# Two self-attention passes: output products with the heads side by side, and their sums in a product of their own

### Which function is being tuned?

```python
def split_heads(t):
    return t.reshape(t.shape[:-1] + (N_HEADS, D_HEAD)).swapaxes(-2, -3)
Q = split_heads(Xn @ Wq + bq); K = split_heads(Xn @ Wk + bk); V = split_heads(Xn @ Wv + bv)
scores = jnp.einsum('bhqd,bhkd->bhqk', Q, K) / jnp.sqrt(jnp.float32(D_HEAD))
A = jax.nn.softmax(jnp.where(causal, scores, -jnp.inf), axis=-1)
AV = jnp.einsum('bhqk,bhkd->bhqd', A, V)
AV = AV.swapaxes(-2, -3).reshape(X.shape[:-1] + (D_MODEL,))
return AV @ Wo + bo                       # layer 0: Xn = layernorm of x
x = _layernorm(x + attention(x))          # layer 1: the same without the first norm
```

### What was edited?

Sixteen value columns of each head are laid out in strips of 32, with zeros in the other sixteen, so that the two heads e = 0, 1 of a strip add into one PSUM region: the eight heads of a half stand side by side on 128 partitions. The sums come from further products, the same probabilities times a block that has ones in the sixteen columns of head e: each head's sum stands on the sixteen partitions that hold its output. The ones column, the two copies of ScalarE, turn_out and turn_mixed go. normalize reads both regions of out_ps, takes 1/sum over 128 x 200, multiplies, and writes the projection's operand; it moves in VectorE's order from behind take_max(b + 1, 0) to behind take_max(b, 1), ahead of residual_moments(b - 2).

```diff
@@ -296,7 +298,7 @@
     OUT_ROWS = 32
-    VALUE = HD + 1
+    VALUES = HEADS * OUT_ROWS
     BODY = 4
@@ -317,12 +319,11 @@
         v_raw = mem.sbuf("v_raw", [SEQ, DIM])
-        v_ones = [mem.sbuf(f"v_ones{p}", [SEQ, HEADS * VALUE + OUT_ROWS - VALUE]) for p in range(2)]
+        v_kept = [mem.sbuf(f"v_kept{p}", [SEQ, VALUES]) for p in range(2)]
+        sum_cols = mem.sbuf("sum_cols", [SEQ, 2, OUT_ROWS])
         probs_t = [mem.sbuf(f"probs_t{s}", [SEQ, SLOTS, 2, SEQ]) for s in range(KD)]
-        out_t = mem.sbuf("out_t", [128, 4 * SEQ])
-        inv_sum = mem.sbuf("inv_sum", [SEQ, HEADS])
-        mixed = mem.sbuf("mixed", [SEQ, DIM])
-        mixed_t = mem.sbuf("mixed_t", [128, KD, SEQ])
+        inv_sum = mem.sbuf("inv_sum", [128, KD * SEQ])
+        mixed_t = [mem.sbuf(f"mixed_t{p}", [128, KD, SEQ]) for p in range(2)]
         x_bias = mem.sbuf("x_bias", [SEQ, DIM])
@@ -416,7 +416,10 @@
                 for p in range(2):
-                    chain(nc.gpsimd.memset(v_ones[p][:, :], 1.0))
+                    chain(nc.gpsimd.memset(v_kept[p][:, :], 0.0))
+                chain(nc.gpsimd.memset(sum_cols[:, :, :], 0.0))
+                for e in range(2):
+                    chain(nc.gpsimd.memset(sum_cols[:, e, e * HD:(e + 1) * HD], 1.0))
                 chain(nc.gpsimd.memset(neg_max[0][:, :], 0.0))
@@ -445,9 +448,9 @@
                     nc.gpsimd.tensor_tensor(
-                        out=v_ones[p][:, 0:HEADS * VALUE].rearrange("s (h e) -> s h e", h=HEADS)[:, :, 0:HD],
-                        in0=v_raw[:, :].rearrange("s (h e) -> s h e", h=HEADS),
-                        in1=bias_v[:, :].rearrange("s (h e) -> s h e", h=HEADS), op=ALU.add).then_inc(v_ready, 1)
+                        out=v_kept[p][:, :].rearrange("s (i a d) -> s i a d", i=HALF, a=4)[:, :, 0:4:3, :],
+                        in0=v_raw[:, :].rearrange("s (i e d) -> s i e d", i=HALF, e=2),
+                        in1=bias_v[:, :].rearrange("s (i e d) -> s i e d", i=HALF, e=2), op=ALU.add).then_inc(v_ready, 1)
@@ -540,24 +543,11 @@
-                def copy_out(b):
...
-                def mixed_copy(b):
...
                 def step(b, r, j):
...
                     exponentials(b, 0)
-                    if not number(b) or b >= 1:
-                        copy_out(b - 1)
                     if r % PAIR == 0:
@@ -567,8 +557,6 @@
                         values_copy(b + 1, pair_ps)
-                    if not number(b) or b >= 1:
-                        mixed_copy(b - 1)
                     if r % PAIR == 0 and following:
@@ -611,7 +597,7 @@
                     if r:
-                        after(pe, mixed_t_ready, PAIR * p - 1 if not number(p) or p >= 1 else 0)
+                        after(pe, v_copied, PAIR * p if not number(p) or p >= 1 else 0)
                     else:
@@ -664,44 +650,25 @@
                     if s == 0:
-                        after(pe, out_copied, b)
-                    for half in range(2):
-                        for n in range(SLOTS):
-                            h = HALF * s + SLOTS * half + n
-                            i, e = (SLOTS * half + n) // 2, n % 2
-                            at = (2 * s + half) * SEQ
-                            last = nc.tensor.matmul(out_ps[OUT_ROWS * n:OUT_ROWS * (n + 1), at:at + SEQ],
-                                                    v_ones[p][:, VALUE * h:VALUE * h + OUT_ROWS], probs_t[s][:, i, e, :],
-                                                    start=True, stop=True)
+                        after(pe, mixed_t_ready, b)
+                    for of_sums in range(2):
+                        at = (KD * of_sums + s) * SEQ
+                        for e in range(2):
+                            for i in range(SLOTS):
+                                h = HALF * s + 2 * i + e
+                                left = sum_cols[:, e, :] if of_sums else v_kept[p][:, OUT_ROWS * h:OUT_ROWS * (h + 1)]
+                                last = nc.tensor.matmul(out_ps[OUT_ROWS * i:OUT_ROWS * (i + 1), at:at + SEQ], left,
+                                                        probs_t[s][:, i, e, :], start=(e == 0), stop=(e == 1))
                     last.then_inc(applied, 1)
-                def turn_out(b, r, row):
...
-                def turn_mixed(b):
...
-                def project_out(b, less):
+                def project_out(b, p, less):
...
                     for k in range(KD):
-                        last = nc.tensor.matmul(turn_ps[0:SEQ, 0:DIM], mixed_t[:, k, :], w_sb["wo"][:, k, :],
+                        last = nc.tensor.matmul(turn_ps[0:SEQ, 0:DIM], mixed_t[p][:, k, :], w_sb["wo"][:, k, :],
                                                 start=(k == 0), stop=(k == KD - 1))
@@ -714,7 +681,7 @@
                     if not number(b) or b >= 2:
-                        project_out(b - 2, KD * b + 1)
+                        project_out(b - 2, r % 2, KD * b + 1)
                     scores_for_probs(b, 0, r)
@@ -726,8 +693,6 @@
                     apply(b, 0, r % 2)
-                    if back:
-                        turn_out(b - 1, r % PAIR, b)
                     scores_for_probs(b, 1, r)
@@ -736,8 +701,6 @@
                         project_values(b + 1, 0, p + 1)
-                    if back:
-                        turn_mixed(b - 1)
@@ -749,10 +712,8 @@
                 apply(LAST_ROW, 1, LAST_ROW % 2)
-                project_out(LAST_ROW - 1, UNITS)
-                turn_out(LAST_ROW, 1, LAST_ROW + 1)
-                turn_mixed(LAST_ROW)
-                project_out(LAST_ROW, UNITS)
+                project_out(LAST_ROW - 1, (LAST_ROW - 1) % 2, UNITS)
+                project_out(LAST_ROW, LAST_ROW % 2, UNITS)
@@ -802,14 +763,13 @@
-                def normalize(b):
-                    dve.wait_ge(out_turned, b + 1)
-                    after(dve, mixed_turned, b)
-                    view = wide_ps[0:SEQ, :].rearrange("q (h e) -> q h e", h=HEADS)
-                    chain(nc.vector.reciprocal(inv_sum[:, :].unsqueeze(2), view[:, :, HD:VALUE]))
-                    nc.vector.tensor_tensor(out=mixed[:, :].rearrange("q (h e) -> q h e", h=HEADS), in0=view[:, :, 0:HD],
-                                            in1=inv_sum[:, :].unsqueeze(2).to_broadcast([SEQ, HEADS, HD]),
-                                            op=ALU.mult).then_inc(mixed_ready, 1)
+                def normalize(b, p):
+                    dve.wait_ge(applied, KD * (b + 1))
+                    after(dve, projected, b - 1 if not number(b) or b >= 1 else 0)
+                    chain(nc.vector.reciprocal(inv_sum[:, :], out_ps[:, KD * SEQ:2 * KD * SEQ]))
+                    nc.vector.tensor_tensor(out=mixed_t[p][:, :, :].rearrange("p k s -> p (k s)"),
+                                            in0=out_ps[:, 0:KD * SEQ], in1=inv_sum[:, :],
+                                            op=ALU.mult).then_inc(mixed_t_ready, 1)
@@ -843,6 +803,8 @@
                     take_max(b, 1)
+                    if not number(b) or b >= 1:
+                        normalize(b - 1, (r - 1) % 2)
                     if not number(b) or b >= 2:
@@ -850,8 +812,6 @@
                         take_max(b + 1, 0)
-                    if not number(b) or b >= 1:
-                        normalize(b - 1)
                     if not number(b) or b >= 2:
@@ -889,7 +849,7 @@
                 residual_moments(LAST_ROW - 1)
-                normalize(LAST_ROW)
+                normalize(LAST_ROW, LAST_ROW % 2)
                 scale_rows(LAST_ROW - 1)
```

More of the change, by code:

```diff
@@ L353, in self_attention_pass @@
         past_ready = mem.sem("past_ready")
-        out_copied, out_turned = mem.sem("out_copied"), mem.sem("out_turned")
-        mixed_ready, mixed_turned, mixed_t_ready = mem.sem("mixed_ready"), mem.sem("mixed_turned"), mem.sem("mixed_t_ready")
+        mixed_t_ready = mem.sem("mixed_t_ready")
         projected, x_bias_ready = mem.sem("projected"), mem.sem("x_bias_ready")
@@ L541, in exponentials @@
                                          score_ps[0:SEQ, :, 0:2 * SEQ], ACT.Exp, scale=float(HD) ** -0.5).then_inc(probs_ready, 1)
-                def copy_out(b):
-                    act.wait_ge(applied, KD * (b + 1))
-                    after(act, out_turned, b)
-                    nc.scalar.activation(out_t[:, :], out_ps[:, 0:4 * SEQ], ACT.Copy).then_inc(out_copied, 1)
-                def mixed_copy(b):
[L549 to L552, removed]
                 def step(b, r, j):
@@ L580, in _ @@
                 row_range(act, step)
-                copy_out(LAST_ROW)
-                mixed_copy(LAST_ROW)
             @block.tensor
@@ L676, in apply @@
-                    last.then_inc(applied, 1)
-                def turn_out(b, r, row):
[L680 to L688, removed]
```

### What did one profiled run look like?

The page is one execution under the profiler, slowest core; times in us unless marked ns, Lnnn a source line. Parts: engine busy times, 40 slices in busy tenths (PEclk is TensorE's granted clock), DMA queues, the critical chain, the costliest instruction groups (busy, mean ns, idle before and its releaser), DMA issues. The chain is left out here.

```text
span 3074.3 us, 100395 instructions
## 1 busy us (share of the span) xinstructions
PE 2920.0 (95%) x35373; PEld 2054.7 (67%) x35392; DVE 2124.5 (69%) x3824; ACT 1684.1 (55%) x3378; POOL 1483.4 (48%) x2417
## 2 busy tenths in 40 slices
PE   7999899999989999996999799999999999998998
PEld 5777566666655566565777477777777777776455
DVE  4666477777745555554555589989989989986566
ACT  3555466566511111112555378888888888886443
POOL 3555688888800000001544445555555555553565
PEclk9999899999999999997999799999999999999999
DMA  5000299999840000006000068888888888885010
GB/s 137 1 0 1 75 231 233 241 241 236 237 147 14 14 14 0 9 7 149 12 0 0 4 161 191 190 190 192 188 189 192 188 189 192 190 188 121 30 39 32
DMA packets 207445, 358.59 MB, mean 117 GB/s; under 512 B 36508, under 2 KB 162636, under 8 KB 199644
## 3 DMA queue, kind: packets, MB, share of 16 engines
q1 hardware_dynamic: 206028, 355.90, 47.7%
q10 hardware_dynamic: 1296, 1.12, 0.1%
HBM read 264.72 MB, written 85.07 MB: 114 GB/s over the span
## 5 line engine op out<-in xcount | busy, mean ns | idle before, releaser
L2833 DVE TENSOR_REDUCE cross_part_max<-cross_max_ps 100x2 f32<-100x960 f32 (+1 forms) x768 | 855.1, 1155 | 89.4 <-PE cross_max_ps L2738 46.9
L2650 ACT ACTIVATE cross_probs<-cross_prob_ps 124x400 f32<-124x400 f32 x1536 | 731.2, 502 | 174.8 <-PE cross_prob_ps L2750 122.0
L2750 PE MATMUL cross_prob_ps<-cross_query_op,cross_key_op 108*128 108x100 bf16 x6144 | 525.3, 209 | 7.0 <-issue 3.3
L2750 PEld LDWEIGHTS cross_prob_ps<-cross_query_op,cross_key_op 108*128 108x128 bf16 x6144 | 363.9, 97 | 206.9 <-ACT cross_probs L2650 70.8
L2734 PE MATMUL cross_max_ps<-cross_key_op,cross_query_op 96*100 96x480 bf16 (+1 forms) x1536 | 460.2, 373 | 2.2 <-DVE cross_part_max L2833 2.2
L2768 PE MATMUL cross_out_ps<-cross_probs,cross_values 120*32 120x100 f32 x12288 | 343.9, 252 | 0.0
L1072 ACT ACTIVATE moe_tanh_g<-moe_gate_ps 128x512 f32<-128x512 f32 (+1 forms) x112 | 61.7, 551 | 464.8 <-PE moe_up_ps L1125 464.8
L2768 PEld LDWEIGHTS cross_out_ps<-cross_probs,cross_values 120*32 120x32 f32 x12288 | 259.1, 110 | 30.8
L787 DVE TENSOR_REDUCE attn_row_max<-attn_score_ps 100x8 f32<-100x800 f32 x128 | 127.1, 993 | 203.6 <-PE attn_score_ps L627 200.1
L1059 POOL TENSOR_TENSOR moe_rstd<-moe_var_eps,shared_minus_half 128x4 f32<-128x4 f32 x7 | 7.1, 1009 | 536.8 <-DVE moe_var_eps L1277 536.8
L1949 POOL TENSOR_TENSOR memory_parts<-memory_rest,memory_zeros 128x1464 bf16<-128x1464 f32 x63 | 206.9, 3285 | 78.2 <-DVE memory_rest L2193 78.2
(11 more groups left out here) (258 smaller groups left out, 5877.3 us busy)
## 6 DMA issues: line engine op xcount, KB each, us to landing
cross_key_op<-key_parts SPq DMA_DIRECT2D x384, 183.0 KB, 2.8
key_parts<-memory_parts SPq DMA_DIRECT2D x567, 122.0 KB
cross_key_op<-key_parts SPq DMA_DIRECT2D x384, 122.0 KB, 2.7
memory_keys<-in_ctx SPq DMA_DIRECT2D x32, 1320.0 KB
cross_keys<-in_ctx SPq DMA_DIRECT2D x32, 1320.0 KB
cross_key_op<-key_parts SPq DMA_DIRECT2D x384, 61.0 KB, 3.4
memory_keys<-in_ctx SPq DMA_DIRECT2D x32, 124.0 KB
cross_keys<-in_ctx SPq DMA_DIRECT2D x32, 124.0 KB
```

Of the source, the lines that this page charges most:

```text
L2650: nc.scalar.activation(probs[:, c, i, :], prob_ps[0:LAST, i % 2, 0:FOUR_Q], ACT.Exp, scale=SCALE).then_inc(probs_ready, 1)
L2750: last = nc.tensor.matmul(prob_ps[0:FULL, i % 2, n * SEQ:(n + 1) * SEQ], key_op[g][:, c, i, n * TILE:n * TILE + FULL], query_op[:, FOUR * ...
L2833: nc.vector.tensor_reduce(part_max[:, h:h + 2, c], max_ps[0:SEQ, 2 * pair:2 * pair + 2, 0:chunk_width(c)], AX.X, ALU.max).then_inc(max_tak ...
```

### How long did it take before?

| | before |
|---|---|
| time, median of 3 runs | 3072.01 us |
| the profiled execution's own time | 3076.3 us |
| its span in the trace | 3074.3 us |
| mean granted TensorE clock | 0.976 |
| 180 to 240 us (first self attention), busy of 60 us | PE 58.27, DVE 40.59, ACT 34.59, POOL 30.73 |
| 1500 to 1560 us (second self attention), busy of 60 us | PE 58.41, DVE 34.37, ACT 32.52, POOL 27.59 |
| first and last output product (L673) start at | 38.6 and 1730.4 us |

### What was expected?

TensorE and VectorE take turns bounding a row of some 9 us. About 62 rows at 1.05 us make 65 us; 3072 + 65 - 3 gives 3134 us, 8 times in 10 between 3080 and 3165; slower by over 0.2%: 0.85.

### Did it help?

Run time went up by 2.0%.

| | before | after |
|---|---|---|
| time, median | 3074.2 us (4 runs) | 3137.99 us (4 runs, 3135.41 to 3145.88) |
| ratio | | 1.0204, 95% interval 1.0186 to 1.0222 |
| the profiled execution: its time, its span | 3076.3, 3074.3 us | 3145.88, 3144.1 us |
| mean granted TensorE clock | 0.976 | 0.975 |
| first self attention, 180 to 240 us: PE, DVE, ACT busy of 60 us | 58.27, 40.59, 34.59 | 52.16, 42.40, 27.54 |

A forecast was written before the change was run, and what follows sets the result against it.

The forecast's parts named there:

- a row longer by 1.05 us: Each full-pipeline row: residual sum, turn_neg and all behind start 1.2 us later, less 0.17 us for turn_mixed.
- Its main step: normalize's reciprocal, 16 to 200 elements a partition: 6.1 ns for each further element, so 1.2 to 1.4 us.
- The idle time subtracted: Ahead of the residual sum: VectorE idle 0.45 us, normalize about 1.65 us, so the sum and turn_neg start 1.2 us later.
- The turn taken out: turn_mixed removed: 0.34 us for two overlapping turns, some 0.17 us of it on the path, given back each row.
- The doubled products: Output products doubled, 0.33 us on each half: one hides under the maximum, the other under what follows.
- the first turn (turn_out): turn_out removed: its time falls into TensorE's wait for VectorE's maximum, so this brings next to nothing.
- The ends of the passes: Ends of the two passes lose their turns and copies: some 3 us back.
- the strongest way to the other side: Reciprocal costs 0.36 us like the product, normalize 0.75, sum delayed 0.3 at most: about 3070 us; faster 0.09, within 0.2% 0.06.
- Its premise: In that rival: the slope between one and sixteen elements comes from the strided PSUM read, not the division.

### Why was the prediction right, and where a step of it was not?

**The main cause.** The change puts a division of 128 x 200 elements where VectorE's next work is the residual sum. TensorE's next turn of the negated maximum (turn_neg) waits for that sum, because it writes the PSUM bank that the sum reads. The division takes 1.41 us where the old one, of 16 elements, took 0.256 us and stood elsewhere in the row. With a copy of the same shape in its place the kernel took 3093.1 instead of 3138.0 us: 45 of the 64 us. Added alone to the kernel before, in the same place, it made 3118.1 of 3074.8 us, 43 us more. Nearly all of the rest is the second set of output products, those of the sums: with the copy and without them the kernel took 3075.4 us, as before.

**The forecast of 3134 us rested on a row longer by 1.05 us; it was 1.07 (from one residual sum to the next 10.09 us against 9.02), and the time 3138 us.** Its own terms, 1.2 us of delay less 0.17, make 1.03 us. Its main step, that the cost of a reciprocal grows by 6.1 ns an element, so 1.2 to 1.4 us for 200, came true as 1.41 us; the line itself gives 1.38, and no row stood behind the lower end. That step is worth keeping: the trace before had the operation at 1 and at 16 elements (164 and 256 ns), and the line through them reached the untried size. By the slope from 1 to 200 elements, (1407 - 164) / 199, it is 6.25 ns. The product that follows took 0.366 us, as forecast from another of its shape. The Trainium skill says in "VectorE: DVE Perf Modes" (First, the fixed hardware budget) that a reciprocal runs on iterative divide operations with a repeat count of 8. This case's trace agrees in that an element of it costs several times one of the product: 6.25 ns against 1.05 ns (425 ns for 256 elements, 366 for 200), a factor of 6.

**The idle time subtracted.** The forecast took 0.45 us of VectorE's idle time off the 1.65 us of normalize (the reciprocal and its product) and called the rest, 1.2 us, the delay of turn_neg. Measured: 1.78 us of work, and turn_neg 1.16 us later (3.48 instead of 2.32 us behind the start of the values' products of the second half). The size was right by errors that cancel, which is luck: the work was 0.13 us longer, and the overlap of neighbouring instructions on VectorE, 0.10 us between negation and reciprocal and 0.08 between product and sum, was left out. Less 0.45 and 0.18, and with 0.03 for the product's wait for the reciprocal, 1.78 us make 1.18, by which the sum came later. The reciprocal alone, in the kernel before, cost 0.75 us a row: 1.39 us less the same 0.45 and 0.18 is 0.76.

**The turn taken out.** The second turn (turn_mixed) was to give back 0.17 us a row. In the changed kernel turn_neg came 1.16 us later and the row was 1.07 us longer, so 0.09 us came back in the rest of the row; with the copy it was 0.07 us (0.34 and 0.27), and with neither division nor second products 0.10 us (0.12 and 0.02). The term was some half of its forecast size.

**The doubled products.** Of the added output products one half was to hide under the row maximum, the other under what follows: without the second products the changed kernel took 3136.0 us, the same within the intervals. Right, as long as the division is there; without it they cost 18 us. In the half of the first turn (turn_out) taking it away brings nothing, as forecast: the scores start 1.18 us after the first product before and 1.19 us after it now, held by a maximum of 0.99 us.

**The ends of the passes.** The sum took 3 us back for the turns and copies that go there. In the profiled executions no such gain remained: between first and last residual sum the passes grew by 62.8 us, 3.5 less than 62 rows of 1.07 us, but 7.5 us were added ahead of the first sum and between the passes, 70.3 us in all. One row of the first pass took 11.50 us (residual sums at 59.02 and 70.52 us), in a stretch, 50 to 80 us, where the granted clock was 0.89; before, it was 1.00 in that stretch. The medians differ by 64 us, and the profiled execution was the longest of the four, so whether the term had the right sign stays open.

**The step that missed is the one behind the strongest way to the other side.** It said that with a reciprocal as cheap as the product the time would be about 3070 us, since turn_mixed and the freed VectorE would give back what the products add. With a copy of 0.36 us in the reciprocal's place the time was 3093.1 us. With VectorE out of the way TensorE sets the time from the values' products to turn_neg, and there the second products, which stand ahead of the output projection, count in full: 0.34 us, of which 0.07 came back in the rest of the row. Without these products as well it was 3075.4 us. So the change would have lost some 19 us even with a division as cheap as a copy, and the forecast's rival was too kind to it. Its premise, that the slope came from the strided PSUM read, was open to a look as well: sixteen elements with the same stride from SBUF took 244 ns in the kernel before, against 256 from PSUM, and 200 elements from SBUF, in the kernel before with one reciprocal added, took 1396 ns, against 1407 from PSUM in the changed kernel.

```profile
L2866 DVE RECIPROCAL cross_inv_sum<-cross_weighted 100x16 f32<-100x16 f32 x32 | 7.8, 244 | 0.0
```

**Place, not work.** With normalize moved behind the residual sum and the instruction that takes the maximum off the queries (less_max), the second pass gained (9.41 us a row) and the first lost (10.42), since there 0.90 us of layernorm statistics (norm_moments) then stood ahead of the next maximum as well, and the kernel took 3132.6 us. With norm_moments moved behind that maximum too, all the work kept, it took 3107.6 us, 30 of the 64 us less. VectorE was busy 42.40 of 60 us in the changed kernel, so on the whole it did not lack time; the work stood at the wrong place. Of the 34 us that this version still loses, 0.43 and 0.38 us a row explain 25. In the profiled executions, 38.1 us apart, 28.5 lie between the first and last residual sums of the passes, 5.3 ahead of the first sum (58.39 instead of 53.10 us) and 4.3 between the passes; why these two grew stays open.

### What carries over to other kernels?

Before an elementwise operation is widened to save turns and copies, look for the same operation in the trace at two sizes and draw the line: a division per head became a division per output element here, 200 instead of 16, at six times the price of a product for each. Then ask which engine waits for the first instruction behind it: 1.8 us of VectorE work, in place of 0.7 us elsewhere in a row in which VectorE had been idle for 2.9 us, cost most of the 1.07 us a row, because it stood ahead of the one sum that frees a shared PSUM bank. Two costs in one stretch on two engines do not add; taking one away shows the other, the second products cost 2 us, within the noise, with the division in place and 18 us without it.

### What did the runs show of the hardware beyond that?

In the kernel with normalize and norm_moments both moved back the plain scaling of a row to normed, 100 x 256, takes 1060 ns (median of 32) where it takes 406 ns in the changed kernel. The instructions of that line in that kernel (duration ns min/median/max):

```profile
L741 DVE TENSOR_SCALAR attn_normed<-layer_x_tokens,attn_mean_var,attn_rstd x32: 412/1060/1112, 8.6 to 302.0; 100x256 f32 x24, 100x256 f32<-100x256 f32 x8
```

It starts together with GpSimd's mask over the probabilities, and ends 0.15 us behind it:

```profile
207.50 1.06 DVE L741 TENSOR_SCALAR attn_normed<-layer_x_tokens,attn_mean_var,attn_rstd 100x256 f32 x1 [0.24 <-POOL attn_rstd L430]
207.51 0.90 POOL L463 TENSOR_SCALAR_AFFINE_SELECT attn_probs_t<-attn_probs_t 100x800 f32<-100x800 f32 x1
```

In the changed kernel, between 100 and 300 us, the same instruction never overlaps one of GpSimd. The kernel before has such a scaling of 100 x 256 in the stage behind the first self-attention too, and there 30 of 32 start while a GpSimd product runs. The 32 took 403 ns at least, 2554 in the median and 3042 at most. In 27 of the 30 it ended 0.14 to 0.16 us behind the GpSimd instruction under which it had started; the other three started in that instruction's last 0.15 us and took 0.40 us.

```profile
459.47 2.97 POOL L1951 TENSOR_TENSOR memory_parts<-memory_rest,memory_parts 128x1464 bf16<-128x1464 f32 x1
459.59 3.00 DVE L2237 TENSOR_SCALAR layer_x_tokens<-memory_summed,memory_mean_var,memory_rstd 100x256 f32 x1
```

The Trainium skill says in "SBUF — State Buffer" (SBUF: two separate sides) that VectorE, for some of its instructions, and GpSimd take one shared pair of ports, which the one that starts first holds for its whole instruction while the other is blocked. The trace agrees in that VectorE's instruction ends only behind GpSimd's, at 208.56 against 208.41 us and at 462.59 against 462.44 us. In the first pair VectorE's record starts 0.01 us ahead of GpSimd's, so the order of the records does not tell which of them held the ports. That it ends 0.15 us behind, and not 0.4 us as for a whole instruction run after the block, is not explained by this; no run here moved the two apart on purpose.
